# State-space stage: the product with C goes from GpSimd to VectorE, convolution and skip term go to TensorE as diagonal products

**Trace summary.** How to read it: one execution, slowest core, us unless ns; L and a number is a source line. 1 busy time by engine, 2 the same in 40 slices (tenths; PEclk the granted TensorE clock), 3 DMA queues, 4 the chain that set the end, 5 groups by cost and what they waited for, 6 DMA issues and landing times. The chain is left out here.

```text
span 5635.4 us, 99380 instructions
## 1 busy us (share of the span) xinstructions
PE 4255.4 (76%) x34426; PEld 3955.0 (70%) x34426; DVE 3530.2 (63%) x8224; ACT 2306.8 (41%) x5338; POOL 986.5 (18%) x1016
## 2 busy tenths in 40 slices
PE   3334555555499873888699999999999999996483
PEld 3333444444389831777699999999999999995483
DVE  7776999999756556333465566556555556555365
ACT  7665333333255400000155554555555555552152
POOL 3332332322366501000000000000000000000202
PEclk9999777777788865677699999999999999997597
DMA  6662000000156432000300011001100110000522
GB/s 172 171 167 71 4 4 4 4 4 2 40 204 222 183 106 48 7 11 4 117 12 11 11 56 57 11 11 54 57 11 11 41 68 11 11 9 23 172 72 88
DMA packets 201491, 330.06 MB, mean 59 GB/s; under 512 B 32033, under 2 KB 154062, under 8 KB 189072
## 3 DMA queue, kind: packets, MB, share of 16 engines
q1 hardware_dynamic: 185040, 235.73, 14.0%
q0 software_dynamic: 16320, 92.84, 4.7%
HBM read 232.52 MB, written 95.95 MB: 58 GB/s over the span
## 5 line engine op out<-in xcount | busy, mean ns | idle before, releaser
L314 ACT ACTIVATE dec_prob<-dec_logit,dec_neg_max 128x256 f32<-128x256 f32 x1024 | 512.7, 502 | 502.3 <-DVE dec_neg_max L366 501.6
L2696 POOL TENSOR_TENSOR dec_oT_low<-dec_hid,dec_oT_high 128x512 fp32r<-128x512 f32 x128 | 165.2, 1310 | 2852.8 <-DVE dec_oT_high L2770 2852.8
L263 PE MATMUL dec_psO<-dec_v,dec_pT 128*128 128x64 f32 x4096 | 513.7, 268 | 0.0
L303 ACT ACTIVATE dec_pT<-dec_psT 128x512 f32<-128x512 f32 x512 | 304.7, 595 | 505.2 <-PE dec_psT L249 502.7
L366 DVE CUSTOM_DVE_ANT_0 dec_logit<-dec_psS,dec_bias 128x256 f32<-128x256 f32 x1024 | 391.9, 420 | 172.7 <-issue 128.6
L263 PEld LDWEIGHTS dec_psO<-dec_v,dec_pT 128*128 128x128 f32 x4096 | 497.7, 192 | 0.0
L803 PE MATMUL ssm_psSum<-ssm_state,ssm_ident 128*128 128x256 f32 x1024 | 288.0, 450 | 210.7 <-POOL ssm_state L939 210.7
L939 POOL TENSOR_TENSOR ssm_state<-ssm_state,ssm_rowsC 128x4096 f32<-128x4096 f32 x32 | 293.1, 9158 | 739.3 <-DVE ssm_state L1020 739.3
L803 PEld LDWEIGHTS ssm_psSum<-ssm_state,ssm_ident 128*128 128x128 f32 x1024 | 234.5, 232 | 264.0 <-POOL ssm_state L939 221.7
L502 PE MATMUL bias_psP<-bias_rhs,bias_on 128*128 128x24 bf16 x4096 | 184.9, 181 | 282.0 <-ACT bias_on L525 154.3
L502 PEld LDWEIGHTS bias_psP<-bias_rhs,bias_on 128*128 128x128 bf16 x4096 | 174.2, 104 | 292.6 <-issue 257.7
(11 more groups left out here) (579 smaller groups left out, 13383.0 us busy)
## 6 DMA issues: line engine op xcount, KB each, us to landing
bias_spread<-bias_distT_in SPq DMA_DIRECT2D x512, 128.0 KB, 3.1
xat_raw<-dec_w_in POOLq DMA_DIRECT2D x24, 1024.0 KB, 9.5
dec_w_high<-xat_high POOLq DMA_DIRECT2D x24, 1024.0 KB, 4.3
dec_w_low<-xat_low POOLq DMA_DIRECT2D x24, 1024.0 KB, 7.3
m_w_all<-m_w_in SPq DMA_DIRECT2D x28, 512.0 KB, 9.4
distance_bias<-bias_bo SPq DMA_DIRECT2D x64, 128.0 KB, 1.9
dec_bias_next<-distance_bias SPq DMA_DIRECT2D x32, 256.0 KB, 2.6
dec_ctxT_high<-dec_ctx_high SPq DMA_DIRECT2D x32, 256.0 KB, 2.6
```

What stands on the lines that cost most here:

```text
L263: last = pe.matmul(self.psO[g % 2][:, qt, columns], self.pT[:, h % 2, kt, qt * P:(qt + 1) * P], self.v[:, g % 2, kt, columns], start=(kt = ...
L303: act.activation(self.pT[:, h % 2], self.psT[:], ACT.Copy).then_inc(self.pT_kept.sem, 1)
L314: last = act.activation(self.prob[:, s % 2, qt, :], self.logit[:, s % 2, qt, :], ACT.Exp, bias=self.neg_max[:, s % 2, qt:qt + 1], scale=-1 ...
```

**Timings so far.**

| | us |
|---|---|
| time, median of 3 runs (lowest to highest) | 5714.2 (5648.0 to 5716.1) |
| profiled execution, its own time / its span | 5636.9 / 5635.4 |
| busy over the span: TensorE, VectorE, ScalarE, GpSimd | 4255.4, 3530.2, 2306.8, 986.5 |
| state-space stage, first scan of a state to the next stage's first VectorE operation | 546.9 to 1533.4 |
| window 923 to 1049, one batch: VectorE, TensorE, ScalarE, GpSimd busy | 116.8, 71.6, 46.9, 36.3 |
| 32 sums of states on TensorE, back to back (128x256 each) | 7.07 |
| the 128x2 operation on VectorE (L140) behind the one of the same size at 934.08 | 0.17 |
| first batch's L957 x4, before GpSimd has begun | 1.38 |

**Reference program.**

```python
proj = layernorm(hidden) @ in_w.T + in_b
x, gate = proj[..., :512], proj[..., 512:]
x = silu(causal_depthwise_conv(x, conv_w) + conv_b)     # 4 taps in each channel
params = x @ xp_w.T                                     # dt_raw (64), b (16), c (16)
dt = softplus(dt_raw @ dtp_w.T + dtp_b)
a = -exp(A_log)
# over time t, for every channel d and state n
state = exp(dt_t[..., None] * a) * state + (dt_t * x_t)[..., None] * b_t[:, None, :]
y_t = einsum('bdn,bn->bd', state, c_t) + D * x_t
...
out = hidden + (y * silu(gate)) @ out_w.T + out_b
```

**Modification.** VectorE multiplies the state by C itself (`read`), and GpSimd has no work left in the stage. The convolution becomes 16 matmuls with diagonal weights, and its bias is added as ScalarE copies the result out of PSUM. The skip term becomes one more diagonal matmul ahead of the 16 sums, so `finish` is one operation instead of two. The diagonal weights are built once. `read` of tile 3 stands behind `start_steps`, ahead of `finish(2)` and `finish_steps`.

```diff
+        tap_w = m.sb("tap_w", [P, IT, TAPS, P])
+        skip_w = m.sb("skip_w", [P, IT, P])
...
+                def convolve(b):
+                    pe.wait_ge(*proj_kept.at(2, b))
+                    for j in range(IT):
+                        for k in range(TAPS):
+                            last = pe.matmul(psP[j // 2][:, j % 2, :], tap_w[:, j, k, :], line[:, j, k:k + S],
+                                             start=(k == 0), stop=(k == TAPS - 1))
+                        if j % 2:
+                            last.then_inc(convolved.sem, 1)
...
                 def sum_states(j, b):
                     pe.wait_ge(*read_out.at(j + 1, b))
                     if j >= 2:
-                        pe.wait_ge(*skipped.at(j - 1, b))
+                        pe.wait_ge(*y_ready.at(j - 1, b))
+                    pe.matmul(psSum[j % 2][:], skip_w[:, j, :], u[:, bass.ds(b % 2, 1), j, :][:, 0], start=True, stop=False)
                     for n in range(NST):
-                        last = pe.matmul(psSum[j % 2][:], ident[:], state[j % 2][:, n, :], start=(n == 0),
+                        last = pe.matmul(psSum[j % 2][:], ident[:], state[j % 2][:, n, :], start=False,
                                          stop=(n == NST - 1))
...
                     sum_states(0, b)
+                    if after:
+                        convolve(b + 1)
                     sum_states(1, b)
...
                 def tanh_conv(b):
+                    for n in range(2):
+                        act.wait_ge(*convolved.at(n + 1, b))
+                        for c in range(2):
+                            j = 2 * n + c
+                            last = act.activation(conv[:, j, :], psP[n][:, c, :], ACT.Identity, bias=taps[:, j, TAPS:TAPS + 1])
+                    last.then_inc(conv_done.sem, 1)
                     act.wait_ge(*conv_done.at(1, b))
...
-            @block.gpsimd
-            def _(pool):
-                with pool.Fori(0, B) as b:
-                    for j in range(IT):
-                        pool.wait_ge(*scanned.at(j + 1, b))
-                        pool.wait_ge(*rows_kept.at(NST, b))
-                        pool.tensor_tensor(state[j % 2][:], state[j % 2][:], rowsC[:], ALU.mult).then_inc(
-                            read_out.sem, 1)
...
-                def convolve(b, link):
...
+                def read(j, b):
+                    if j == 0:
+                        dve.wait_ge(*rows_kept.at(NST, b))
+                    dve.wait_ge(*scanned.at(j + 1, b))
+                    dve.tensor_tensor(state[j % 2][:], state[j % 2][:], rowsC[:], ALU.mult).then_inc(read_out.sem, 1)
+
                 def finish(j, b):
...
-                    dve.scalar_tensor_tensor(out=y[:, j, :], in0=u[:, slot, j, :][:, 0], scalar=skip[:, j:j + 1],
-                                             in1=psSum[j % 2][:], op0=ALU.mult, op1=ALU.add).then_inc(skipped.sem, 1)
-                    dve.wait_ge(*skipped.at(j + 1, b))
-                    dve.tensor_tensor(y[:, j, :], y[:, j, :], gated[:, slot, j, :][:, 0], ALU.mult).then_inc(
+                    dve.tensor_tensor(y[:, j, :], psSum[j % 2][:], gated[:, slot, j, :][:, 0], ALU.mult).then_inc(
                         y_ready.sem, 1)
...
                     scan(0, b, before)
+                    read(0, b)
                     if before:
                         output(b - 1)
                     scan(1, b, before)
-                    if after:
-                        convolve(b + 1, link)
+                    read(1, b)
                     finish(0, b)
                     scan(2, b)
+                    read(2, b)
                     if after:
                         silus(b + 1, link)
                     finish(1, b)
                     scan(3, b)
                     if after:
                         start_steps(b + 1, link)
+                    read(3, b)
                     finish(2, b)
                     if after:
                         finish_steps(b + 1, link)
...
+                for j in range(IT):
+                    for k in range(TAPS):
+                        dve.tensor_scalar(tap_w[:, j, k, :], ident[:], taps[:, j, k:k + 1], None, ALU.mult)
+                    dve.tensor_scalar(skip_w[:, j, :], ident[:], skip[:, j:j + 1], None, ALU.mult)
```

More of the change, by code:

```diff
@@ L687, in scan_stage @@
         stored = m.counter("stored", 16, ahead=16)
-        chain = m.counter("chain", 26)
+        chain = m.counter("chain", 23)
         last_chain = m.counter("last_chain", 14)
         setup = m.counter("setup")
+        halved = m.counter("halved")
         normed = m.counter("normed", 1)
@@ L695, in scan_stage @@
         proj_kept = m.counter("proj_kept", 4)
+        convolved = m.counter("convolved", 2)
         conv_done = m.counter("conv_done", 1)
@@ L712, in scan_stage @@
         added = m.counter("added", IT)
-        skipped = m.counter("skipped", IT)
         y_ready = m.counter("y_ready", IT)
@@ L831, in _ @@
                 pe.wait_ge(*const_in.at(16 * 12))
+                pe.wait_ge(*setup.at(1))
                 project_in(0)
+                convolve(0)
                 project_params(0)
@@ L1079, in _ @@
                 dve.tensor_scalar(a[:], a[:], -1.0, None, ALU.mult)
-                dve.tensor_scalar(taps[:], taps[:], 0.5, None, ALU.mult)
+                dve.tensor_scalar(taps[:], taps[:], 0.5, None, ALU.mult).then_inc(halved.sem, 1)
+                dve.wait_ge(*halved.at(1))
+                for j in range(IT):
+                    for k in range(TAPS):
+                        dve.tensor_scalar(tap_w[:, j, k, :], ident[:], taps[:, j, k:k + 1], None, ALU.mult)
+                    dve.tensor_scalar(skip_w[:, j, :], ident[:], skip[:, j:j + 1], None, ALU.mult)
                 dve.tensor_scalar(in_b[:, IT:], in_b[:, IT:], 0.5, None, ALU.mult).then_inc(setup.sem, 1)
@@ L1085, in _ @@
                 norm_first(0, link)
-                convolve(0, link)
                 silus(0, link)
```

**Effect.** New time over old: 0.958, so faster.

| | before | after |
|---|---|---|
| time, median (lowest to highest), first comparison, 4 runs each | 5695.7 (5648.0 to 5716.1) | 5446.5 (5436.1 to 5468.0) |
| time, second comparison, 11 and 6 runs | 5641.5 (5630.6 to 5717.7) | 5462.4 (5454.2 to 5500.9) |
| span of the profiled execution | 5635.4 | 5466.2 |
| start of the last VectorE operation of the stage ahead to the first drive of a state | 477.8 to 546.9: 69.1 | 479.3 to 553.1: 73.8 |
| state-space stage, first drive to the next stage's L1552 (L1558) | 546.9 to 1533.4: 986.5 | 553.1 to 1346.2: 793.1 |

The ratio of the first comparison is 0.958 (95% interval 0.951 to 0.965), that of the second 0.970 (0.966 to 0.974).

The account below looks back on a forecast made before the run. VectorE was taken to set the stage's pace, busy 116.8 of 126 us per batch, partly standing still. Per batch -40.2 + 18 - 4 = -26 us; eight give 208, less about 4: 5714 - 204 = 5510 us, between 5425 and 5540.

Parts of the forecast that it names:

- one long operation that began and ended with GpSimd's product: VectorE's four convolution steps: 9.85 us against 1.38 in the first batch, starting 0.16 us ahead of GpSimd's 8.89 us product.
- Product on VectorE: State-space stage: four products with C added to VectorE per batch, 4.5 us each with the gap, so 18 us.
- Stops: VectorE standing still in three overlong operations besides the convolution: 7.1 + 8.6 + 7.2, so 22.9 us removed per batch.
- The fourth product: Last product with C, placed in VectorE's 5.01 us wait for ScalarE's exponentials, takes 4 us off that wait.
- A batch: One batch of the state-space stage: -40.2 + 18 - 4 = -26 us, or about 100 instead of 126.
- The last batch: Counted like the others at -26 us, so that eight batches give 208 us.
- The 20 matmuls added on TensorE: TensorE's additional work, about 4.4 us at 7.07 for 32, was to stay beneath VectorE.
- Building the diagonals and the first convolution: Diagonal weights and first convolution were to give back about 4 us of the 208 gained.
- The starting point: Time of the kernel before, 5714 us, from which 204 us were taken to reach 5510.
- The strongest way to no gain: VectorE's stops are not GpSimd's and stay (23 us), reads queue between scan and sums; a batch loses some 3 us: 5690.

**Why the prediction was right.**

The prediction was 5510 us, in a range from 5425 to 5540, as a fall of 204 us from 5714; the changed kernel took 5446 us beside four runs of the kernel before (249 less) and 5462 us beside eleven (179 less). The traces put the gain at 189 us.

**The main cause: GpSimd's product with C and those VectorE operations that ran into it exclude each other, and the change took GpSimd out of the way.** In the kernel before, VectorE stood still for about 31 us (7.1 + 8.5 + 8.6 + 7.2) of each batch of 126 inside operations that the profile counts as busy. The stage fell from 986.5 to 793.1 us, by 193.4. Moving the product alone gave 131.7 of it; convolution and skip term gave 54.5 alone and the remaining 61.7 on top of the moved product. The exclusion was shown in three ways. With the product alone moved to VectorE, the stage fell from 986.5 to 854.8 us, though VectorE had 18 us of work more per batch. With the product left on GpSimd and only convolution and skip term moved to TensorE, the stage fell to 932.0 us, and the stop turned up at the next operation, a drive of 12.96 us instead of 4.42. With a product on GpSimd, on a tile of its own, that nothing waits for, the changed kernel's stage rose from 793.1 to 989.9 us.

The prediction read that VectorE's stops were GpSimd's doing from one long operation that began and ended with GpSimd's product. It can be seen a second time in the first batch of the kernel before. VectorE's timeline there, then GpSimd's:

```profile
559.99 4.40 DVE L1015 TENSOR_TENSOR ssm_state<-ssm_rowsB,ssm_dtu 128x4096 f32<-128x4096 f32 x1
564.50 17.13 DVE L1020 TENSOR_TENSOR_SCAN ssm_state<-ssm_decay,ssm_state 128x4096 f32<-128x4096 f32 x1
```

```profile
560.26 12.82 POOL L939 TENSOR_TENSOR ssm_state<-ssm_state,ssm_rowsC 128x4096 f32<-128x4096 f32 x1 [83.70 <-DVE ssm_state L1020]
```

GpSimd's product comes 0.27 us behind the drive and takes 12.82 us instead of 8.86, the drive's remaining 4 us more. The scan behind it takes 17.13 us instead of 8.69, and ends 8.55 us after the product does.

The Trainium skill says this in "SBUF — State Buffer", section "Who interferes with whom": VectorE's second pair of SBUF ports is also GpSimd's only one, and "only the shared port pair causes contention, and it's an exclusive lock". The traces agree as far as the exclusion goes: with the product left on GpSimd, 8.83 us of it cost a drive 8.54 us. That the ports are what is shared, no run here shows by itself.

**The terms.** Product on VectorE: 4.5 us with its gap was forecast for each, 4.42 measured without it. Stops: operations of 128x2 and 128x1024 that took 7.23, 9.85 and 8.38 us take 0.17, 1.22 and 1.22, as forecast. The fourth product was forecast to fill 4 us of a wait in which VectorE stood for ScalarE's exponentials: with that product put ahead of the operation that starts the exponentials, and so out of the wait, the stage rose by 29.5 us, 4.2 in each of seven batches. A batch: 100 us forecast, 99.0 measured as the mean of seven.

**What was mis-sized.**
- The last batch was priced like the other seven, at 26 us. It prepares no next batch, so it has neither the convolution's own 6.5 us nor the wait for exponentials to lose. Its stops were as long as those of the others (7.2 us, and 8.3 at each of three products with the gate). It fell by 16.7 us (116.5 to 99.8). The other seven fell by 25.2 us each, 176.7 in all, which with 16.7 makes 193.4 instead of 8 x 26 = 208.
- The 20 matmuls added on TensorE, 16 for the convolution and 4 for the skip term, were forecast at 4.4 us a batch, from 7.07 us for 32. That took records for products: each such product leaves two records in the trace, so the 32 are the 16 sums of one tile, and the convolution's 16 products take 7.08 us. With the four skip products the added work is 10 to 12 us per batch. It cost little, since TensorE does most of it beneath VectorE's work; VectorE's waits for sums grew from 13.9 to 19.6 us in the whole stage, about 9 us of both in the last batch.
- Building the diagonals and the first convolution: 4 us forecast, 4.7 measured as what the work ahead of the first drive grew by.
- The starting point: 5714 was the median of three runs. Eleven runs of the kernel before later gave 5641.5, from 5631 to 5718. From there the same 204 us lead to 5437. So 5510 stood 48 us above the 5462 of the second comparison: the start was 73 too high and the gain 25 too large. That the two errors run against each other is luck, but the range did not hang on it: 5437, or 5714 less the measured 179, 5535, lies inside as well.

The strongest way to no gain was that the stops had another cause and would stay, which would have made a batch only some 3 us shorter. It did not come: of the four long operations of a batch the convolution's is gone from VectorE and the other three take 0.17 and 1.22 us.

**What to carry to other kernels.**

An operation that takes many times what others of its shape take may be standing and not busy; compare it with such a neighbour, and look for the other engine whose operation ends with it. Work handed to GpSimd to relieve VectorE need not relieve it: here 8.86 us on GpSimd held VectorE up for 7 to 8.6 us, and the same product on VectorE cost 4.42. Moving the operation that stands still only moves the stop to the next one, as the convolution's removal alone showed (55 us of stage, with the skip term, where the convolution's 14.9 us in seven batches alone suggest 104).

**What the runs showed of the hardware.**

Not every VectorE operation stops. VectorE's timeline of the kernel before, with GpSimd's product running from 932.43 to 941.28:

```profile
932.17 0.66 DVE L1037 SCALAR_TENSOR_TENSOR ssm_xo<-ssm_x,ssm_psOut 128x512 f32<-128x512 f32 x1
932.94 0.75 DVE L122 BATCH_NORM_STATS2 ssm_norm_out_stats<-ssm_xo 128x6 f32<-128x256 f32 x2
933.79 0.25 DVE L134 BATCH_NORM_AGGREGATE ssm_norm_out_mv<-ssm_norm_out_stats 128x2 f32<-128x6 f32 x2
...
941.34 0.17 DVE L140 TENSOR_SCALAR ssm_norm_out_half<-ssm_norm_out_var 128x2 f32<-128x2 f32 x1
```

The statistics (0.75 us) and their aggregation (0.25 us), with one input from SBUF, ran beside it. So did operations with an input from PSUM: four `TENSOR_SCALAR` of 128x256 from PSUM took 1.64 us beside a product (from 1011.72) and 1.64 without one in the changed kernel. The first `TENSOR_SCALAR` behind the statistics, on 128x2 elements in SBUF, stood until the product was over: it lasted 7.23 us, from 934.08 to 941.31. A `TENSOR_TENSOR` of 128x256 with both inputs in SBUF, the gate's product of the last batch, stood likewise: 8.78 us where it takes 0.43 alone. The Trainium skill, "SBUF — State Buffer", section "Who interferes with whom", draws the line in the same place: VectorE operations with two SBUF inputs, and `tensor_scalar` among those that can enter a two-port mode, contend with GpSimd; one SBUF input outside such a mode does not.

TensorE's granted clock fell to the lower level in the changed kernel's waits for VectorE. The windows around one sum of 16 states (us, busy us of TensorE, its weight loads, VectorE, ScalarE and GpSimd, then the granted clock):

```profile
982.00:990.00 8.00, 0.00 (x0) 0.00 (x0) 7.97 (x3) 6.25 (x14) 0.00 (x0) 0.64 0.00 0
990.00:991.20 1.20, 1.02 (x3) 0.85 (x4) 1.20 (x3) 1.20 (x4) 0.00 (x0) 0.50 0.00 0
991.20:995.00 3.80, 3.80 (x12) 3.10 (x11) 3.70 (x2) 0.89 (x3) 0.00 (x0) 0.58 0.00 0
995.00:999.80 4.80, 4.80 (x23) 3.93 (x21) 4.80 (x1) 0.00 (x0) 0.00 (x0) 1.00 0.00 0
```

Over 8 us in which TensorE had no work the granted clock averaged 0.64, and in the 1.2 us behind them it stood at 0.50, that is 1.2 GHz; the skip product took 1.22 us instead of 0.60 to 0.70, and 16 sums 8.66 instead of 7.07. Over the stage the granted clock rose from 0.75 to 0.85, with TensorE busy in 575 of 793 us instead of 548 of 986.

A later stage, which no kernel here touches, has two lengths: from the first to the last residual sum of the linear attention 375 us with a granted clock of 0.70 over it, or 390 us with 0.66, in four and three of seven traces. It was 375 in the trace of the kernel before and 390 in the first of the changed one. These 15 us are most of why the profiled spans lie 169 us apart where the stage with its preparation gained 189.
